# Part of the output product is done during the last two attention heads

**Profile.** One profiled execution on the slowest core, in us unless ns is written; L12 is line 12 of the kernel. 1 busy time (PEld: TensorE's weight loads), 2 busy tenths in 40 slices (PEclk: granted clock), 3 DMA queues, 4 the chain that ended last, 5 costly groups with the idle time before them and its releaser, 6 DMA issues.

```text
span 2915.8 us, 45487 instructions; the slowest of 8 cores (2897.9 to 2915.8 us)
## 1 busy us (share of the span) xinstructions
PE 2750.3 (94%) x14722; PEld 1423.9 (49%) x14944; DVE 1681.8 (58%) x2448; ACT 1092.1 (37%) x1653; POOL 59.0 (2%) x113
## 2 busy tenths in 40 slices
PE   4989999998999999999999899999999997999996
PEld 2457486487844444444334444444444443444442
DVE  5556565554346666666667656675766765433343
ACT  3223232232268888888843333333322330000002
POOL 0000000000000000000000000000000000000000
PEclk9999999999999999999999999999999998999998
DMA  8885595554433545322454644554644647645456
GB/s 203 198 212 155 163 233 198 178 169 120 135 105 87 113 110 103 93 84 73 134 152 145 117 82 84 102 123 87 140 93 87 155 85 164 151 86 112 84 150 227
DMA packets 73506, 385.83 MB, mean 132 GB/s; under 512 B 9152, under 2 KB 9152, under 8 KB 48064
## 3 DMA queue, kind: packets, MB, share of 16 engines
q0 software_dynamic: 16208, 160.44, 30.8%
q1 hardware_dynamic: 57072, 222.47, 22.7%
HBM read 443.64 MB, written 90.24 MB: 183 GB/s over the span
## 4 chain that ended last, share of the span: by engine, by line
PE 82%; DVE 6%; DMA 4%; issue 4%; ACT 2%; DVEq 0%; ACTq 0%; SPq 0%; POOL 0%; POOLq 0%
PE ps L830 26%; PE ps L634 21%; PE ps L905 12%; PE ps L698 6%; PE ps L768 6%; PE ps L737 5%; PE ps L792 4%; ACT P L1029 2%; DMA hre<-hd 2%; PE ps L592 1%; DVE R L1326 1%; DMA raw<-wkb 1%; PE ps L840 1%; PE ps L608 1%; DMA xf<-x_all 1%
## 5 line engine op out<-in xcount | busy, mean ns | idle before, releaser
L1029 ACT ACTIVATE P<-ps 128x1024 bf16<-128x1024 f32 x512 | 520.1, 1026 | 107.4 <-PE ps L698 66.5
L830 PE MATMUL ps<-YB,uraw 128*128 128x512 bf16 x1458 | 329.2, 379 | 1.6
L768 PE MATMUL ps<-P,VB 128*128 128x512 bf16 x994 | 298.6, 379 | 16.2 <-DVE Oun L1300 13.1
L988 ACT COPY sc<-ps 128x256 f32<-128x256 f32 (+1 forms) x258 | 112.8, 437 | 512.2 <-PE ps L634 499.9
L1090 ACT COPY us<-ps 128x512 f32<-128x512 f32 x192 | 112.5, 587 | 446.9 <-PE ps L830 446.9
L1326 DVE TENSOR_TENSOR R<-P,P 128x1024 bf16<-128x1024 bf16 x256 | 176.7, 691 | 174.3 <-ACT P L1029 167.3
L1464 DVE TENSOR_TENSOR us<-ps,us 128x512 f32<-128x512 f32 x192 | 131.1, 690 | 210.9 <-ACT us L1090 113.0
L830 PE MATMUL ps<-YT,uS 128*128 128x512 bf16 x1004 | 232.2, 382 | 4.2 <-DVE YT L1384 3.0
L830 PEld LDWEIGHTS ps<-YB,uraw 128*128 128x128 bf16 x1488 | 145.6, 98 | 175.6
L698 PE MATMUL ps<-QT,km 128*128 128x512 bf16 x753 | 225.8, 380 | 5.5 <-ACT P L1029 2.7
L905 PE MATMUL ps<-comb,hre 128*128 128x512 bf16 x881 | 211.2, 385 | 18.9 <-DMA hre<-hd 15.1
(11 more groups left out here) (165 smaller groups left out, 3951.3 us busy)
## 6 DMA issues: line engine op xcount, KB each, us to landing
uraw<-w POOLq DMA_DIRECT2D x31, 2048.0 KB, 15.3
draw<-w2b POOLq DMA_DIRECT2D x16, 2048.0 KB, 15.7
xf<-x_all SPq DMA_DIRECT2D x28, 1024.0 KB, 13.0
raw<-wvb POOLq DMA_DIRECT2D x8, 2048.0 KB, 19.0
vd<-stg SPq DMA_DIRECT2D x16, 1024.0 KB, 5.6
raw<-wk_bf SPq DMA_DIRECT2D x8, 2048.0 KB, 12.2
raw<-wv_bf SPq DMA_DIRECT2D x8, 2048.0 KB, 12.3
VB<-vd SPq DMA_DIRECT2D x16, 1024.0 KB, 8.7
```

The source lines that it names most:

```text
L768: last = e.matmul(bank(4 + hh), VB[h % 2][:, t * 128:(t + 1) * 128], P[m % 4][:, hh * 512:(hh + 1) * 512], start=(t == 0), stop=(t == TAU ...
L830: last = e.matmul(bank(b), left, token_part(p, YB, YT, kj, 0, 512), start=(p in ("P1", "P2", "P7") and kj == 0), stop=(kj == 7), skip_grou ...
L988: e.copy(sc[which][j][:, 0:width], bank(b)[:, 0:width]).then_inc(s_cp, 1)
L1029: e.activation(P[m % 4][:, :], ps[m % 2][:, :], AF.Exp, bias=EXP_SHIFT, scale=EXP_SCALE).then_inc(s_exp, 1)
```

**Timings so far.**

| | before |
|---|---|
| time, median of 3 executions | 2912.22 us (2910.81 to 2970.42) |
| profiled execution: its own time | 2917.37 us |
| profiled execution: span of the slowest core | 2915.8 us (cores 2897.9 to 2915.8) |
| TensorE (PE) busy | 2750.3 us (94%) |
| VectorE (DVE) busy | 1681.8 us (58%) |
| ScalarE (ACT) busy | 1092.1 us (37%) |
| mean granted TensorE clock, cores | 0.987 to 0.989 |

**Task.**

```python
attn = _ring_attention(q, k, v)                       # 16 heads of 128
attn = attn.transpose(0, 2, 1, 3).reshape(B, S, HIDDEN)
return attn @ wo.T + bo                               # the output product
...
x = x + _layernorm(_L0_attn_ref(_layernorm(x), ...))  # follows it, row by row
x = x + _layernorm(_L0_ffn_ref(_layernorm(x), W1, W2, W3))
```

**Change tried.** Thirteen heads (0 to 12) of row tile 0 of the output product are done in the tiles of heads 14 and 15, one product a tile from tile 10 of head 14 on, in banks 6 and 7. VectorE adds the bias and puts each of the four results by (`early`). After the last tile, row tile 0 gets heads 13 and 14, then row tile 1 does 15 heads in banks 6, 4, 5 and 7; the row sums of the last head come after its second bank. Once the last head's result is there, row tiles 0 and 1 get head 15. From row tile 2 on the order is as before, but its second bank waits for the evictions of all of row tile 1. The loads of Wo are issued at other tiles.

```diff
@@ -136,6 +136,7 @@
 
     Wo = at("Wo", 4 * 8192, BF16, 32)
     bo = at("bo", D, F32, 96)
+    early = [at(f"early{c}", 512, F32, 120 + 2 * c) for c in range(4)]
     YB = at("YB", 16 * SP, BF16, 104)
     YT = at("YT", 3 * 4096, BF16, 136)
     ar = [at(f"ar{i}", D, F32, 160 + 8 * i) for i in range(2)]
@@ -289,6 +290,8 @@
         s_bo = sem("s_bo")
         s_xo = sem("s_xo")
         s_om = sem("s_om")
+        s_pm = sem("s_pm")
+        s_pe = sem("s_pe")
         s_oev = sem("s_oev")
         s_nmr = sem("s_nmr")
         s_y = sem("s_y")
@@ -371,6 +374,14 @@
             else:
                 e.wait_ge(s_ur[f % 3], 16 * ((f + 2) // 3))
 
+
+
+        BEGIN = 14 * TAU + 10
+        EARLY = 13
+
+        def output_bank(i, c):
+            return bank((6, 4, 5, 7)[c] if i == 1 else c)
+
         def hst_done(e, k):
             e.wait_ge(s_hst[k % 4], 16 * (k // 4 + 1))
 
@@ -414,7 +425,7 @@
                 e.dma_start(out=bo[:, :], in_=brow[0:1, :].partition_broadcast(128)).then_inc(s_bo, 16)
                 for c in range(4):
                     for z in range(4):
-                        e.wait_ge(s_sc, TAU * 14 + 4 * (4 * c + z))
+                        e.wait_ge(s_sc, TAU * 14 + (z if c == 0 else 3 * (4 * c + z) - 8))
                         e.dma_start(out=Wo[:, c * 8192 + z * 2048:c * 8192 + (z + 1) * 2048],
                                     in_=wo_bf[c, :, z * 2048:(z + 1) * 2048]).then_inc(s_wo[c], 16)
                 e.wait_ge(s_nrm, NH)
@@ -740,7 +751,30 @@
                     if steps[-1] == 7:
                         last.then_inc(s_pj, 1)
 
+                def early_output(m):
+                    c, k = divmod(m - BEGIN, EARLY)
+                    if k == 0:
+                        e.wait_ge(s_wo[c], 16 * 4)
+                        if c < 2:
+                            e.wait_ge(s_bc, 4 * NB)
+                            e.wait_ge(s_be, 3 * NB)
+                            e.wait_ge(s_nrm, EARLY)
+                        else:
+                            e.wait_ge(s_pe, c - 1)
+                        if c == 1:
+                            e.wait_ge(s_rc, 14)
+                        if c == 3:
+                            e.wait_ge(s_rc, 15)
+                    x = e.matmul(bank(6 + c % 2), attnT[:, k * SP:k * SP + 128], Wo[:, c * 8192 + k * 512:c * 8192 + (k + 1) * 512],
+                                 start=(k == 0), stop=(k == EARLY - 1))
+                    if k == EARLY - 1:
+                        x.then_inc(s_pm, 1)
+
                 def row_sums(h):
+                    if h == 14:
+                        e.wait_ge(s_pe, 2)
+                    if h == 15:
+                        e.wait_ge(s_pe, 4)
                     e.wait_ge(s_tree, 14 * (h + 1))
                     if h + 1 < NB:
                         e.wait_ge(s_be, 3 * (h + 1) + 1)
@@ -776,6 +810,8 @@
                         scores(m + 1)
                     if h < NB:
                         woven(h, t)
+                    elif BEGIN <= m < BEGIN + 4 * EARLY:
+                        early_output(m)
                     if t == 10 and h >= 1:
                         row_sums(h - 1)
                     if m >= 1:
@@ -789,30 +825,34 @@
 
                 def output_part(i, c, heads):
                     for k in heads:
-                        last = e.matmul(bank(c), attnT[:, k * SP + i * 128:k * SP + (i + 1) * 128],
-                                        Wo[:, c * 8192 + k * 512:c * 8192 + (k + 1) * 512], start=(k == 0), stop=(k == NH - 1))
+                        last = e.matmul(output_bank(i, c), attnT[:, k * SP + i * 128:k * SP + (i + 1) * 128],
+                                        Wo[:, c * 8192 + k * 512:c * 8192 + (k + 1) * 512],
+                                        start=(k == (EARLY if i == 0 else 0)), stop=(k == NH - 1))
                     return last
 
-                for i in range(8):
-                    if i == 0:
-                        e.wait_ge(s_nrm, NH - 1)
-                        for c in range(4):
-                            if c == 2:
-                                row_sums(NH - 1)
-                            e.wait_ge(s_wo[c], 16 * 4)
-                            output_part(0, c, range(NH - 1))
-                        e.wait_ge(s_nrm, NH)
-                        for c in range(4):
-                            output_part(0, c, [NH - 1]).then_inc(s_om, 1)
-                        e.wait_ge(s_oe, NH)
-                        e.wait_ge(s_oa, NH)
-                        e.wait_ge(s_rc, NH)
-                    else:
-                        for c in range(4):
-                            if c == 1 and i >= 2:
-                                y_transposes(i - 2)
-                            e.wait_ge(s_oev, 4 * (i - 1) + c + 1)
-                            output_part(i, c, range(NH)).then_inc(s_om, 1)
+                e.wait_ge(s_nrm, NH - 1)
+                for c in range(4):
+                    output_part(0, c, range(EARLY, NH - 1))
+                e.wait_ge(s_pe, 3)
+                output_part(1, 0, range(NH - 1))
+                e.wait_ge(s_oe, NH)
+                e.wait_ge(s_oa, NH)
+                output_part(1, 1, range(NH - 1))
+                row_sums(NH - 1)
+                output_part(1, 2, range(NH - 1))
+                e.wait_ge(s_rc, NH)
+                output_part(1, 3, range(NH - 1))
+                e.wait_ge(s_nrm, NH)
+                for i in range(2):
+                    for c in range(4):
+                        output_part(i, c, [NH - 1]).then_inc(s_om, 1)
+                for i in range(2, 8):
+                    for c in range(4):
+                        if c == 1:
+                            e.wait_ge(s_oev, 8)
+                            y_transposes(i - 2)
+                        e.wait_ge(s_oev, 4 * (i - 1 if i > 2 else 0) + c + 1)
+                        output_part(i, c, range(NH)).then_inc(s_om, 1)
                 y_transposes(6)
 
 
@@ -1314,6 +1354,12 @@
 
                 e.wait_ge(s_memset, 4)
                 block_sums(0)
+
+                def early_out(c):
+                    e.wait_ge(s_bo, 16)
+                    e.wait_ge(s_pm, c + 1)
+                    e.tensor_tensor(early[c][:, :], bank(6 + c % 2), bo[:, c * 512:(c + 1) * 512], ALU.add).then_inc(s_pe, 1)
+
                 tree = [0]
                 for h in range(NH):
                     f0, f1 = R[2 * (h % 2)], R[2 * (h % 2) + 1]
@@ -1363,6 +1409,12 @@
                             block_total(h, 1)
                         if i == 13 and h >= 1:
                             normalise(h - 1)
+                        if h >= 14:
+
+                            for c in range(4):
+                                if (BEGIN + EARLY * (c + 1) - 14 * TAU) // 2 + 1 == 16 * (h - 14) + i:
+                                    early_out(c)
+                early_out(3)
                 recip(NH - 1)
                 normalise(NH - 1)
 
@@ -1390,7 +1442,7 @@
                     e.tensor_tensor(b12, b22, b12, ALU.subtract).then_inc(s_fT, 1)
                     e.tensor_tensor(t[2], b21, t[1], ALU.subtract).then_inc(s_fT, 1)
 
-                e.wait_ge(s_bo, 16)
+                e.wait_ge(s_pe, 4)
                 for i in range(8):
                     n1, n2 = 32 + 2 * i, 33 + 2 * i
                     b = (n1 % 2) * 32
@@ -1400,7 +1452,8 @@
                         e.wait_ge(s_yn, i - 1)
                     for c in range(4):
                         e.wait_ge(s_om, 4 * i + c + 1)
-                        e.tensor_tensor(a[:, c * 512:(c + 1) * 512], bank(c), bo[:, c * 512:(c + 1) * 512], ALU.add).then_inc(s_oev, 1)
+                        bias = early[c][:, :] if i == 0 else bo[:, c * 512:(c + 1) * 512]
+                        e.tensor_tensor(a[:, c * 512:(c + 1) * 512], output_bank(i, c), bias, ALU.add).then_inc(s_oev, 1)
                         if c >= 1:
                             e.wait_ge(s_oev, 4 * i + c)
                             e.bn_stats(sb_st[:, b + (c - 1) * 6:b + c * 6], a[:, (c - 1) * 512:c * 512])
```

**After the run.** Run time stayed within half a per cent, up by 0.49%.

The kernel with the change is slower by half a per cent: ratio to the kernel before 1.0049, 95% interval 1.0028 to 1.0071, on 2912.2 us about +14 us (8 to 21), some 2926.5 us. The plain medians of all executions, 3083.0 and 2941.4 us, can't be compared: in some executions of either kernel one die runs at a lower clock, and the ratio leaves them out.

What follows compares the result with a forecast made beforehand. ScalarE's exponential was taken to pace the last two heads and TensorE the output stage. Heads +5, later result +1.8, output gain -2 and clock +1 made about +5 us, +4 after overlap: 2916 us, range 2907 to 2926.

Steps and rivals of the forecast that it cites:

- the wait for Wo: Last two heads: waits for Wo's first quarter and VectorE's early evictions may together add 1 us.
- The clock behind the wait: Output stage: clock falls to its lower level after the wait in row tile 2, costing 1 us.
- Five products a tile: Last two heads: 1.10 us a tile over the exponential's 0.98, 52 x 0.12 = 6 us, less about 2 hidden.
- The later last result: After the heads: last head's row sums come behind 8 + 30 products, not 30, so the result comes 1.8 us later.
- The idle time in row tile 2: Output stage: TensorE, done after 5 us, stands until about 18 us, some 13 us idle replacing the saved work.
- The reason given for that idle time: Row tile 2: transposes need row tile 1's banks 4 to 7, which VectorE evicts behind its chain for tile 0.
- Row tile 1 ahead of the result: Output stage: 392 products left instead of 452 would give 13.2 us; about 2 us of gain left after idle time.
- The sum: Whole kernel: +5 + 1.8 - 2 + 1 = about +5 us, less some overlap, so +4.
- The strongest way to the other side: Heads absorb most of the 52 products, tile 2's wait is short: 13.2 - 1.8 - 2 us won, 2903 us.

**Why the prediction was right and wrong.**

The prediction said 2916 us, 2907 to 2926: 4 us slower. Measured was a ratio of 1.0049, some 2926.5 us: the right side, more than three times the size, just outside the range.

**The main cause.** The change lengthens the last two heads (from the issue of Wo's first load to the last values product) by 10.75 us and shortens the output stage (from there to the last output product) by nothing. In the heads, 7.75 us come from one wait, that of the first early product for the first quarter of Wo: with another operand in these 13 products, and the wait for that quarter only behind them, the heads took 73.0 us instead of 80.75. The remaining 3.0 us are the 52 products. In the output stage VectorE's work on the row tiles ahead takes back all that the missing products free: counted from the last values product it begins row tiles 0 to 3 at 18.97, 32.44, 44.73 and 59.15 us before, and at 18.92, 32.40, 44.69 and 59.26 us after (core 0 of both).

**The failed step: the wait for Wo.** The prediction put waits for Wo's first quarter and for VectorE's early evictions together at 1 us, and named no row for it. The evictions cost nothing that the waits show; the quarter cost 7.75 us. A row for it was at hand, the values' load on the page before. It stands first below, then the time that the 16 loads of Wo took to land, before (core 0) and after (core 6), and the stretch of the wait after:

```profile
VB<-vd SPq DMA_DIRECT2D x16, 1024.0 KB, 8.7
...
DMA to landing us min/median/max: 4.1/4.4/10.1
...
DMA to landing us min/median/max: 4.0/4.3/16.2
...
1424.00:1436.00 12.00, 4.98 (x30) 2.27 (x31) 3.57 (x6) 3.72 (x4) 0.53 (x1) 0.81 0.98 301
```

The quarter is four loads of 512 KB, issued within 2.1 us right behind the bias (1,024 KB) and beside the next values (1,024 KB), and was wanted ten tiles, some 10 us, later. On the slowest core it was issued at 1415.32 and the first product that needed it ran at 1433.53, with the 16 DMA engines 98% busy from 1424 to 1436 us. The first of the four landed 12.2 us after its issue, the last, issued 1.6 us later, after 16.2 us. Before, with the same bias and values beside it, the first load of Wo already took 8.7 to 11.6 us on the eight cores, but nothing needed it until the heads were done. So the values and the bias account for most of the delay and the four loads in a row for the rest; this is argued from these rows, and no earlier issue was tried.

**The clock behind the wait.** 2.7 of the 7.75 us aren't standing but slow products: on the slowest core the granted clock was 0.50 (1.2 GHz) when they ran again after 7 us of idle time, and 0.94 over the heads, against 1.00 without the wait. The prediction counted 1 us for the clock in the output stage and none in the heads. The Trainium skill, "TensorE: Matmul & The Clock Gate", section "What's actually happening", describes the half clock as the gate's resting state, which activity lifts; the trace of the slowest core agrees, with 1.00 when each of the two long waits began and 0.50 at their end.

**Five products a tile.** Predicted: 52 times 0.12 us, less 2 us hidden, so +4. Measured without the wait: +3.0 us. Right: a steady row of tiles did become TensorE's, at 1.08 us each. The granted clock took some of it back: six cores had 0.98 in the heads before, and 1.00 with five products a tile and no wait. Against the two cores that had 1.00 before as well (68.5 us) the products cost 4.4 us.

**The later last result.** Predicted: 1.8 us later, as row sums come behind 38 products and not 30. They did start 8.2 us behind the first output product on the slowest core after, 6.5 us before. The normalisation came only 0.65 us later in the median (16.3 us against 15.65 from the last values product). Most of the rest was won on the first leg of the trip through memory: the store of the inverted sums landed after 1.4 us on all cores, where it took 2.1 to 3.7 us before. Why it was quicker stays open. The step was right for the row sums and too large for the result.

**The idle time in row tile 2.** Predicted: TensorE stands from 5 to 18 us behind the last result, some 13 us. Measured: 10.0 to 12.5 us on all cores. This step was right, and it decides that the output stage gains nothing. With 48 early products left out altogether, the stage took 123.25 us, against 122.5 before. The medians of the change as it is add up as follows: 52 products x 0.22 = 11.4 us less work; idle time 2.55 + 10.8 against 3.6, 9.75 us more; and since the stage came out 0.25 us longer, some 2 us are left for the lower clock. On the slowest core 16 transposes took 1.87 us behind the wait, against 1.05 where the clock was up.

**The reason given for that idle time was only half of it.** The prediction laid it to row tile 1's banks, which the transposes need, and to VectorE's chain. With the transposes of tile 0 moved behind tile 2, none of tile 1's banks was in the way, and 8.2 us of idle time appeared one step later, for the eviction of tile 2's first bank. The stage took 121.4 us, 1.35 less. What limits there is VectorE: 13.5 us from the start on tile 0 to the start on tile 1, and it can't start before the last head's result. Products done ahead of that result only make TensorE arrive earlier at this queue. The Trainium skill, "Perfetto Trace Analysis", section "Optimization Strategy", advises to look for the gap on the engine that should be full and then for the semaphore that ends it; here that led to VectorE's eviction in both orders.

**Row tile 1 ahead of the result costs 2.9 us.** With the early products kept and tile 1 put back behind the result, the output stage took 119.85 us, against 122.75. The result itself came 4.1 us sooner, and TensorE's idle time in the stage was 11.4 us in all, against 13.6. So doing the 60 products of tile 1 ahead of the result filled one wait and opened a longer one. The row sums moved forward with it, and the two were not tried apart.

**The sum.** The prediction's terms add up to +5.8 us; it wrote about +5 and took 1 off for overlap. With the 7.75 us of the wait in place of 1 us, the same terms give +12.6 us, against 11 measured over the two stretches.

**The strongest way to the other side** was that the heads take up most of the products and the wait in tile 2 is short, at 2903 us. The first half is nearly true once the wait for Wo is gone (3.0 us for 52 products); the second isn't.

**What to carry to other kernels.**

- Before work is moved to an earlier place, read when its operand lands there, beside what else is in the DMA engines then. Here a load that was early enough for its old place cost 7.75 us in the new one, more than the moved products themselves.
- Work moved ahead of a result pays only if the engine behind it can take what follows sooner. Leaving the moved work out altogether tests this: if the stage isn't shorter then, no better placing of it helps in this order.
- A wait of TensorE can be dearer than its length: add what the products behind it take at the lower clock, here 1.7 us or more behind waits of 3.4 to 7.2 us.

**What the runs showed of the hardware.**

The clock's share was larger than expected. A wait of 5.1 us (median) lengthened its stretch by 7.75 us, half as much again. On the slowest core the clock was at 1.00 in the first microseconds of the 7 us wait, and 0.50 at its end and for about 4 us of products behind it. It dipped once more, to 0.81, from 1445.0 to 1451.6 us, while TensorE was fully busy. This second dip came on cores 4 to 7 alone, the four of one die, for 5.1 to 6.7 us on each; cores 0 to 3 had none. Heads less the wait took 1.7 to 2.2 us more than the 73.0 without it on cores 0 to 3, and 2.3 to 3.7 us more on cores 4 to 7. So half as much again holds for the median of all eight cores, and the part that surely follows the wait is nearer to 2 us. Why the second dip came isn't settled by these runs.

In exchange, the waits that remain in the heads with one more product a tile didn't lower the clock at all: 1.00 over 73 us on all cores. The kernel before, with four products a tile and 63.4 us busy of 70 (core 0), had 0.98 on six cores and 1.00 on two.
